# Plain fp32 products in place of split fp16 ones in a four-layer kernel, and a decay matrix built by a scan

## The edit

The products of q, k, v, out, wout, the B-C pairs and the read-out of the state are done with fp32 operands, one matmul for three. Their high and low parts and the scale of 64 go away. fc1, fc2, z, the B, C and dt projections and both FFNs stay split. The weights of these fp32 products are loaded straight to where they are used; wout is scaled by norm_w in place on ScalarE. The decay matrix is no longer exp of a segment sum: ScalarE takes one small exponential of the steps, with -200 added in the first row of each chunk so that the scan starts afresh at each head, TensorE spreads the steps of each head over 128 partitions by an fp32 transpose of a broadcast column (four for each group), and VectorE runs a scan that multiplies by the step and adds 1 where the entry of the diagonal stands. GpSimd's mask is gone. The state has two buffers in fp32. All four step lists and the order of the weight loads (fc1, wout, fc2, dn1, up1) are new.

```diff
-    "wk": (KD, D, False, WS), "wv": (KD, D, False, WS), "wq": (KD, D, False, WS), "wo": (KD, D, False, WS),
...
+DIRECT = {"wk": (KD, D), "wv": (KD, D), "wq": (KD, D), "wo": (KD, D), "wout": (KI, D)}
...
+            def token_rows32(dst, which, act32, w, needs):
+
+                nk = DIRECT[w][0]
+                for k in range(nk):
+                    needs(k)
+                    for j, i in enumerate(which):
+                        last = mm(dst[:, j * D:(j + 1) * D], act32[:, k, tile_tokens(i)], direct[w][:, k, :],
+                                  start=k == 0 and j == 0, stop=k == nk - 1, skip_group_check=True)
+                return last
...
-                    pe.wait_ge(xl_done, h + 1)
+                    pe.wait_ge(xt_in[h], 16)
                     if h == 0:
-                        pe.wait_ge(lo_done[f"w{which}"], 1)
-                    ready(channel_tiles(dst, [(f"w{which}", m * P) for m in range(KD)], xh, xl, tokens(h)), name)
+                        pe.wait_ge(w_in[f"w{which}"], 16)
+                    for m in range(KD):
+                        for k in range(KD):
+                            last = mm(dst[:, m * HT:(m + 1) * HT], direct[f"w{which}"][:, k, m * P:(m + 1) * P],
+                                      xt[:, k, tokens(h)], start=m == 0 and k == 0, stop=k == KD - 1,
+                                      skip_group_check=True)
+                    ready(last, name)
...
-            def seg(c):
+            def spread(c):
+
+                pe.wait_ge(step_done, c // TPH + 1)
                 for g in range(NG):
-                    name = f"seg{c}_{g}"
+                    name = f"spread{c}_{g}"
                     dst = fill(name)
-                    group = slice(g * GH, (g + 1) * GH)
-                    if c == 0:
-                        pe.wait_ge(masks, 5)
-                    pe.wait_ge(Rh_done, c * NG + g + 1)
-                    mm(dst[:], after16[:], Rh[:, c % 2, group, :], start=True, stop=False)
-                    pe.wait_ge(Rl_done, c * NG + g + 1)
-                    ready(mm(dst[:], after16[:], Rl[:, c % 2, group, :], start=False, stop=True), name)
+                    for j in range(GH):
+                        of_head = step[:, c, g * GH + j:g * GH + j + 1].to_broadcast([P, P])
+                        last = nc.tensor.transpose(dst[:, j * P:(j + 1) * P], of_head, ident[:])
+                    ready(last, name)
...
-                    ready(three(dst[:], bch[part, 0, tile_tokens(c)], bcl[part, 0, tile_tokens(c)],
-                                bch[part, 1:, tile_tokens(c)], bcl[part, 1:, tile_tokens(c)], True, True), name)
+                    ready(mm(dst[:], bc32[part, 0, tile_tokens(c)], bc32[part, 1:, tile_tokens(c)], start=True, stop=True),
+                          name)
...
-                    last = three(d4[:, :, j, :], bch[:, 1 + j, tile_tokens(c)], bcl[:, 1 + j, tile_tokens(c)],
-                                 sth[:, :, j, :], stl[:, :, j, :], j == 0, j == GH - 1)
+                    last = mm(d4[:, :, j, :], bc32[:, 1 + j, tile_tokens(c)], st[:, (c - 1) % 2, :, j, :], start=j == 0,
+                              stop=j == GH - 1, skip_group_check=True)
...
-                ready(token_rows(dst, tiles(h), ygh, ygl, "wout", lambda k: pe.wait_ge(ygl_done, (h + 1) * TPH)), f"wout{h}")
+                pe.wait_ge(wout_done, 1)
+                pe.wait_ge(ygt_done, (h + 1) * TPH)
+                ready(token_rows32(dst, tiles(h), ygt, "wout", lambda k: None), f"wout{h}")
...
+            def steps_out(h):
+                c = slice(h * TPH, (h + 1) * TPH)
+                act.wait_ge(masks, 5)
+                act.wait_ge(a_done, 2 * (h + 1))
+                nc.scalar.activation(step[:, c, :], aexp[:, c, :], ACT.Exp, bias=heads_off[:]).then_inc(step_done, 1)
...
-                v.tensor_copy(vhh[:, :, tokens(h)], vh32[:, :, tokens(h)]).then_inc(vhh_done, 1)
-                dve.wait_ge(vhh_done, h + 1)
-                low(vhl[:, :, tokens(h)], vh32[:, :, tokens(h)], vhh[:, :, tokens(h)]).then_inc(vhl_done, 1)
...
-                    v.tensor_tensor(Rl[:, c % 2, group, :], al[:, c, group].unsqueeze(2).to_broadcast([P, GH, P]),
-                                    upto16[:].unsqueeze(1).to_broadcast([P, GH, P]), ALU.mult).then_inc(Rl_done, 1)
+                    src = filled(dve, f"spread{c}_{g}")
+                    v.tensor_tensor_scan(E[:, c, g * GH:(g + 1) * GH, :].rearrange("p h t -> p (h t)"), src[:],
+                                         entries[:], 0.0, ALU.mult, ALU.add).then_inc(E_done, 1)
...
-                    g.affine_select(out=e, in_=e, pattern=[[0, GH], [1, P]], compare_op=ALU.is_ge, fill=0.0, base=0,
-                                    channel_multiplier=-1).then_inc(Em_done, 1)
```

More of the change, by code:

```diff
@@ L50 @@
 DECAY_FLOOR = -110.0
+HEADS_OFF = -200.0
 SSM_DENOM = float(D) ** 0.5 / S
@@ L101 @@
     "pe": [
[1 row of a table removed]
[1 row of a table added]
         ("up0", 0, 1), ("out", 1), ("up0", 0, 2), ("up0", 0, 3), ("restsum", 0), ("branch", 0), ("tr", 1),
[1 row of a table removed]
[1 row of a table added]
         ("up0", 1, 4), ("up0", 1, 5), ("hs", 0), ("down0", 1), ("join", 0), ("small", 0), ("bc", 0, 0), ("z", 0),
[5 rows of a table removed]
[L111 to L114, removed]
[1 row of a table added]
+        ("decays", 0), ("spread", 0), ("decays", 1), ("spread", 1), ("pairs", 0), ("bc", 1, 2), ("ds", 0),
[3 rows of a table added]
+        ("turned", 2), ("fc2", 1), ("turned", 3), ("restsum", 1), ("tq", 0), ("wout", 1), ("branch", 1),
[3 rows of a table added]
     ],
     "act": [
[9 rows of a table removed]
-        ("z", 3), ("exph", 3), ("seg", 2), ("decays", 1), ("seg", 3), ("silu", 0), ("silu", 1), ("silu", 2),
[4 rows of a table removed]
[12 rows of a table added]
         ("up1", 0, 4), ("uph1", 0, 4), ("uph1", 0, 5), ("up1", 0, 5), ("up1", 1, 0), ("up1", 1, 1), ("uph1", 1, 1),
[1 row of a table removed]
[1 row of a table added]
         ("uph1", 1, 5),
@@ L135 @@
     "dve": [
[7 rows of a table removed]
-        ("hs", 0), ("up0", 1, 5), ("hsl", 0), ("sum0", 1), ("stats", "ffn0", 1), ("small", 0), ("hat", 1), ("dtr", 0),
[3 rows of a table removed]
-        ("lo", "fc1", 3), ("stl", 0), ("state", 1), ("pairs", 2), ("fc1", 0), ("fc1", 1), ("pairs", 3), ("stl", 1),
[3 rows of a table removed]
-        ("lo", "up1", 4), ("fc2", 0), ("turned", 3), ("sumy", 0), ("stats", "ssm", 0), ("fc2", 1), ("ynorm", 0),
-        ("exact", 1), ("sumy", 1), ("tq", 0), ("stats", "ssm", 1), ("up1", 0, 0), ("ynorm", 1), ("up1", 0, 1),
[3 rows of a table removed]
-        ("last", 1), ("last", 2), ("last", 3),
[3 rows of a table added]
+        ("lo", "wssm", 0), ("res", 1), ("stats", "attn", 1), ("up0", 0, 2), ("exact", 0), ("xa", 1), ("up0", 0, 3),
[5 rows of a table added]
+        ("state", 0), ("pairs", 1), ("spread", 2), ("state", 1), ("y", 0), ("pairs", 2), ("fc1", 0), ("y", 1),
[3 rows of a table added]
+        ("stats", "ssm", 0), ("ynorm", 0), ("exact", 1), ("tq", 0), ("fc2", 1), ("sumy", 1), ("stats", "ssm", 1),
[3 rows of a table added]
+        ("sum1", 3), ("stats", "ffn1", 2), ("stats", "ffn1", 3), ("last", 2), ("last", 3),
     ],
@@ L159 @@
         ("res", 0), ("uph0", 0, 1), ("uph0", 0, 2), ("res", 1), ("uph0", 0, 3), ("uph0", 0, 4), ("uph0", 0, 5),
[L160 to L166, removed]
[2 rows of a table added]
+        ("xdt", 2), ("xdt", 3), ("gate", 0), ("xw", 2), ("gate", 1), ("dx", 3), ("rms", 0), ("gate", 2), ("x2", 0),
[3 rows of a table added]
     ],
 }
-HIGHS, FLOATS = ([step[1] for step in STEPS["act"] if step[0] == kind] for kind in ("hi", "float"))
+HIGHS = [step[1] for step in STEPS["act"] if step[0] == "hi"]
 FILLS = {
@@ L176 @@
     "bc": lambda h, j: [f"bc{h}_{j}"], "decays": lambda h: [f"cum{h}"],
-    "seg": lambda c: [f"seg{c}_{g}" for g in range(NG)], "pairs": lambda c: [f"pairs{c}_{g}" for g in range(NG)],
+    "spread": lambda c: [f"spread{c}_{g}" for g in range(NG)], "pairs": lambda c: [f"pairs{c}_{g}" for g in range(NG)],
     "yi": lambda c: [f"yi{c}"], "yx": lambda c: [f"yx{c}"], "ds": lambda c: [f"ds{c}"],
@@ L201, in build @@
         full = [sem(f"full{i}") for i in range(NBANKS)]
-        attn_w = [sb(f"attn_w_{part}", [P, 4, KD, D], F16) for part in ("hi", "lo")]
+        attn_w, wout_fc2 = sb("attn_w", [P, 4 * KD * D]), sb("wout_fc2", [P, (KI + KF) * D])
         ffn0_w = sb("ffn0_w", [P, 2 * (KD * NUP * P + KH * D)], F16)
         hi, lo = {}, {}
-        for j, n in enumerate(("wk", "wv", "wq", "wo")):
-            hi[n], lo[n] = (attn_w[part][:, j] for part in range(2))
+        direct, at = {}, 0
+        for n in ("wk", "wv", "wq", "wo"):
+            direct[n] = attn_w[:, at:at + KD * D].rearrange("p (k c) -> p k c", k=KD)
+            at += KD * D
+        direct["wout"] = wout_fc2[:, 0:KI * D].rearrange("p (k c) -> p k c", k=KI)
         at = 0
@@ L239, in build @@
         upto, after = sb("upto", [P, P]), sb("after", [P, P])
```

(199 more changed lines are left out.)

86 lines of the change are left out of this document (28 added, 58 removed), and 78 rows, old and new, of the table STEPS.

## What the kernel has to compute

```python
# x: (8, 512, 256) fp32
q, k, v = x @ Wq.T, x @ Wk.T, x @ Wv.T
attn = (q * jnp.cumsum(k * v, axis=-2) * denom) @ Wo.T
x = layernorm(x + attn)
x = layernorm(x + qlinear(silu(qlinear(x, gate)) * qlinear(x, up), down))   # HID = 704
# Mamba2: 8 heads of 64, state 64, per token t
hs = layernorm(x) * ln_w + ln_b
z, xb, B, C, dt = split(hs @ W_in); dt = softplus(dt + dt_bias); dA = exp(-dt * exp(A_log))
state = state * dA_t + (dt_t * x_t) B_t;  y_t = state C_t + D * x_t
yg = y * silu(z);  yn = yg * rsqrt(mean(yg * yg) + EPS) * norm_w
x = layernorm(x + yn @ W_out + gelu(hs @ fc1_w + fc1_b) @ fc2_w + fc2_b + x)
x = layernorm(x + (silu(x @ gate_w.T * gate_s) * (x @ up_w.T * up_s)) @ down_w.T * down_s)
```

## Where the time went without the edit

| | before |
|---|---|
| median of 3 runs | 150.25 us |
| the profiled execution's own time | 150.13 us |
| its span on the slowest core | 148.3 us |
| TensorE busy | 121.4 us (82%), 904 matmuls |
| VectorE busy | 119.5 us (81%), 276 instructions |
| ScalarE busy | 98.1 us (66%), 188 instructions |
| GpSimd busy | 57.5 us (39%), 84 instructions |
| chain that ended last, by engine | TensorE 38%, VectorE 29%, ScalarE 15%, issue 11% |
| ScalarE, Rh (32 of 128x128) | 9.8 us |
| ScalarE, exponential of the segment sums (8 of 128x512) | 4.3 us |
| GpSimd, mask of the decay matrix (8 of 128x512) | 6.0 us |
| TensorE, fp32 transposes of yy (16 of 128x128) | 2.5 us |
| TensorE, the two segment-sum matmuls (16 of 128x512) | 6.1 us |
| VectorE, low parts of the x-side of wout (4 of 128x512) | 2.7 us |

### Its profile

How to read it: one execution, slowest core, us unless ns; L and a number is a source line. 1 busy time by engine, 2 the same in 40 slices (tenths; PEclk the granted TensorE clock), 3 DMA queues, 4 the chain that set the end, 5 groups by cost and what they waited for, 6 DMA issues and landing times.

```text
span 148.3 us, 2656 instructions; the slowest of 8 cores (145.5 to 148.3 us)
## 1 busy us (share of the span) xinstructions
PE 121.4 (82%) x904; PEld 90.1 (61%) x904; DVE 119.5 (81%) x276; ACT 98.1 (66%) x188; POOL 57.5 (39%) x84
## 2 busy tenths in 40 slices
PE   6499409995995659999999999997989987999810
PEld 4378307784784447665663766576968765878600
DVE  0359897877988986689799799999799985579793
ACT  3372638299867942989999976997926661776300
POOL 7000020015526240003999994660183611356521
PEclk9959985799999999999999999999999996999985
DMA  3999999961000000000000296000000000000103
GB/s 97 222 323 312 281 336 202 314 208 57 0 4 2 0 4 4 0 0 0 4 2 2 76 273 256 0 0 0 0 7 0 0 0 4 0 0 2 35 9 106
DMA packets 3984, 11.66 MB, mean 79 GB/s; under 512 B 512, under 2 KB 2048, under 8 KB 3584
## 3 DMA queue, kind: packets, MB, share of 16 engines
q1 hardware_dynamic: 3968, 11.44, 25.4%
HBM read 10.92 MB, written 0.52 MB: 77 GB/s over the span
## 4 chain that ended last, share of the span: by engine, by line
PE 38%; DVE 29%; ACT 15%; issue 11%; DMA 3%; POOL 1%; POOLq 0%; SPq 0%; DVEq 0%; ACTq 0%
PE bank L428 30%; DVE up_lo L907 3%; DVE h L1003 3%; DMA early<-in_xt 3%; DVE ffn_w L893 2%; DVE st L1138 2%; ACT sg L755 2%; ACT stage_a L727 2%; PE bank L477 2%; DVE early L893 1%; PE bank L579 1%; DVE yy L1153 1%; ACT hh L771 1%; PE bank L596 1%; DVE bank L1158 1%
## 5 line engine op out<-in xcount | busy, mean ns | idle before, releaser
L1250 POOL TENSOR_TENSOR hl<-h,hh 128x256 f16<-128x256 f32 x20 | 14.3, 720 | 27.5 <-ACT hh L771 27.4
L1003 DVE SCALAR_TENSOR_TENSOR h<-bank,cols,sg 128x256 f32<-128x256 f32 (+1 forms) x24 | 11.3, 482 | 5.6 <-ACT sg L755 2.9
L755 ACT ACTIVATE sg<-bank,cols 128x256 f32<-128x256 f32 x20 | 9.2, 473 | 8.7 <-PE bank L428 8.4
L428 PE MATMUL bank<-th,ffn_w 128*128 128x256 f16 x60 | 13.0, 290 | 0.2 <-DVE tl L893 0.2
L428 PE MATMUL bank<-th,up_hi 128*128 128x256 f16 x44 | 11.4, 299 | 1.6 <-DVE tl L893 1.6
L428 PE MATMUL bank<-early,attn_w_hi 128*128 128x256 f16 x48 | 10.8, 330 | 2.0 <-DVE early L893 2.0
L428 PE MATMUL bank<-fc_hi,ffn_w 128*128 128x256 f16 x64 | 10.8, 272 | 0.8 <-issue 0.8
L1284 POOL TENSOR_SCALAR_AFFINE_SELECT decay<-decay 128x512 f32<-128x512 f32 x8 | 6.0, 772 | 14.1 <-ACT decay L841 14.1
L428 PE MATMUL bank<-tl,up_hi 128*128 128x256 f16 x44 | 11.4, 299 | 0.0
L428 PE MATMUL bank<-tl,ffn_w 128*128 128x256 f16 x44 | 11.2, 285 | 0.0
L833 ACT ACTIVATE Rh<-upto,ah 128x128 f16<-128x128 f16 x32 | 9.8, 402 | 0.0
(11 more groups left out here) (218 smaller groups left out, 408.0 us busy)
## 6 DMA issues: line engine op xcount, KB each, us to landing
stage_c<-in_dn SPq DMA_DIRECT2D x2, 768.0 KB, 11.9
stage_a<-in_up SPq DMA_DIRECT2D x1, 1408.0 KB, 8.6
stage_b<-in_fc SPq DMA_DIRECT2D x1, 1024.0 KB, 16.0
stage_a<-in_fc SPq DMA_DIRECT2D x1, 1024.0 KB, 7.1
stage_a<-in_up0b SPq DMA_DIRECT2D x1, 896.0 KB, 10.6
decay<-in_wssm SPq DMA_DIRECT2D x1, 776.0 KB, 15.5
early<-in_xt SPq DMA_DIRECT2D x2, 256.0 KB, 5.0
stage_a<-in_up0a SPq DMA_DIRECT2D x1, 512.0 KB, 6.8
```

The source lines that it names most:

```text
L428: op = mm(dst, left, right, start=first and n == 0, stop=last and n == len(pairs) - 1, skip_group_check=True)
L755: nc.scalar.activation(sg[:, q % 2, :], src[:, 0:HT], ACT.Silu, scale=scale[:, 2 * p:2 * p + 1]).then_inc(f["sg"], 1)
L1003: v.scalar_tensor_tensor(out=h32[p0:P, q % 2, :], in0=src[p0:P, c0:c0 + HT], scalar=scale[p0:P, t:t + 1], in1=sg[p0:P, q % 2, :], op0=ALU. ...
L1250: g.tensor_tensor(hl[:, p, tokens(h)], h32[:, q % 2, :], hh[:, p, tokens(h)], ALU.subtract).then_inc(f["hl"], 1)
```

## On the chip

New time over old: 1.087, so slower.

The change makes the kernel slower: 163.39 us (163.08 to 164.35, 4 runs) against 150.28 us, a ratio of 1.087 with a 95% interval of 1.081 to 1.093. In a second set of runs it took 163.79 us, a ratio of 1.090 (1.082 to 1.098).

What follows compares the result with a forecast made beforehand. No engine bounds the whole kernel; TensorE, VectorE and ScalarE are nearly full in the Mamba2 part. 2.4 + 1.5 + 6 - 3 gives 7 to 8 us less, 1 more from ScalarE: 141.5 us, range 136 to 147.

Steps and rivals of the forecast that it cites:

- The conversions saved at the start: Start of the kernel: conversions before the first product and before out, and two low parts, leave the chain, 2.4 us together.
- the reordered weights of the first FFN: First FFN: reordered weight conversions should give 1 to 2 us more, entered in the sum as 1.5.
- VectorE's relief: From 85 us on: VectorE's net 12 us less work is worth about 6 us.
- 1 us of ScalarE's: Whole span: ScalarE loses about 20 us of work, worth 1 us more off the time.
- 3 us of added TensorE work: Fp32 products and transposes add some 8 us to TensorE, of which 3 us lie on the path.
- the start's 3.9 us: Start and first FFN together: 2.4 us from removed conversions and 1.5 us from reordered weight conversions.
- The case named for a slower kernel: All 8 us of TensorE's added work on the path, only 2.4 us won: about 155.5 us; chance of slower 0.07.

## Review

### Why the prediction was wrong

**The main cause: the clock.** The sum took all of TensorE's work at the full clock that the profile before showed, and named added work as the only way to a slower kernel. The measured cause of the slowdown is that the fp32 products of q, k, v and out, on real data, bring TensorE's granted clock down to 0.81 at about 11 us, and it does not come back to 1.00 before the end. With these products fed zeros and everything else kept, the changed kernel took 148.7 us instead of 163.4. With them alone put back to split fp16 it took 150.0 us at the median, and 4 of 48 core records had the low clock instead of 62 of 64 (a core record is one core in one run, low with a mean under 0.86). In the kernel before with nothing but these products in fp32, 16 of 48 had it. Within one execution of the changed kernel, with only TensorE's first steps put back in the order of before, four cores at a clock of 0.80 to 0.81 took 161.5 to 164.1 us and four at 0.96 to 0.97 took 144.4 to 145.7.

The Trainium skill has this as a peak-current limiter, in "TensorE: Matmul & The Clock Gate", section "Seeing it yourself": 13/16 of the clock once three cores of a die run dense matmuls, not tripped by all-zero operands. The trace agrees with the level, 0.81, and the run on zeros with the dependence on data; that current is the cause was not measured here. By that rule a stretch of 361 matmuls that took 52.7 us without a gap at full clock would take 52.7 × 16/13 = 64.9 us, an estimate from that page; the trace has 63.4.

**Where the clock costs the time.** Hardly at the start. The Mamba2 part began at 53.1 us on the slowest core after the change and at 51.7 before, because the first two layers also wait for conversions and DMA. From there to the start of the last layer's up product it took 80.9 us on all eight cores, against 67.7 at the full clock (all eight cores of the run on zeros, and four of the execution with two clocks). The part on the slowest core before, on the slowest core with zeros and on the slowest core after, in this order (length; PE, PEld, DVE, ACT, POOL busy; clock; DMA share; GB/s):

```profile
51.72:123.30 71.58, 65.65 (x487) 45.99 (x487) 64.19 (x135) 55.09 (x115) 35.22 (x41) 1.00 0.10 33
...
52.74:120.40 67.66, 67.31 (x467) 50.45 (x468) 53.75 (x109) 42.76 (x76) 26.43 (x33) 1.00 0.06 23
...
53.07:133.95 80.88, 80.88 (x467) 58.01 (x468) 53.91 (x109) 42.77 (x76) 25.45 (x33) 0.81 0.05 19
```

The relief of the other engines makes it worse: with ScalarE, VectorE and GpSimd out of the way TensorE has no idle time left in which a slower clock could hide. In the kernel before with only q, k, v and out in fp32, the same part took 78.0 us on the two cores with the low clock and 69.8 on cores without it, 8.1 us more; in the changed kernel the low clock costs it 13.2 us.

**The conversions saved at the start: right in size, lost on the way.** The forecast took 2.4 us for the removed conversions of q, k, v and out and 1.5 for the reordered weights of the first FFN. Attention's first sum began at 14.8 us with zeros, at full clock, against 17.4 before. But the check on the first FFN's weights, which needs their low parts and three passes of ScalarE over them, ran at 33.6 us where it had run at 33.5 (over all cores, 32.1 to 33.6 against 31.7 to 33.5), and the Mamba2 part began at 50.0 to 52.8 us instead of 51.1 to 51.8. The weights of the down product reach ScalarE at 20 to 21 us in both kernels; in the new order VectorE also waits for their first low part before it can finish the operand of the first up product. In the run on zeros:

```profile
22.50 0.69 DVE L888 SCALAR_TENSOR_TENSOR ffn_w<-stage_c,ffn_w 128x512 f16<-128x512 int32 x1 [2.51 <-ACT ffn_w L714]
23.11 0.68 DVE L880 TENSOR_TENSOR tl<-bank,th 128x512 f16<-128x512 f32 x1
```

VectorE stood idle for 2.51 us in front of that low part, and the operand's own low part came behind it. No run moved that step, so how much of the loss is its doing stays open.

**The Mamba2 part: net right, and at its floor.** The sum put 6 us of VectorE's relief and 1 us of ScalarE's on the path and 3 us of added TensorE work against them, 4 us net. At full clock the part from the Mamba2 input to the last layer's up product went from 71.6 us (71.1 to 71.6 over the cores) to 67.7, so that net held, by offsetting terms that did not hold. TensorE's own work in it rose by 1.7 us, from 65.65 to 67.31 us busy, where the sum had some 8 us added in all and 3 on the path; and what was won was not the worth of a faster VectorE but TensorE's idle time, 5.9 us before and 0.4 with zeros. From 60 to 120 us TensorE was busy for 57.05 us before on one core and for 59.65 with zeros, while VectorE went from 55.97 to 48.51 and ScalarE from 49.99 to 39.62. There is nothing more to win from those two. The chain of waits on a core at full clock, of the changed kernel with TensorE's first steps in the order of before, shows TensorE handing the path to itself all the way (start us, us, what):

```profile
59.58 6.73 PE bank L422 x48
...
100.74 5.24 PE bank L422 x48
105.98 1.73 PE bank L605 x16
107.71 0.95 PE bank L615 x8
108.66 0.44 PE bank L644 x4
109.10 5.24 PE bank L422 x48
```

**The tail.** The sum had nothing for it. From the last layer's first product to the end the slowest core took 25.0 us before and 26.2 with zeros, 1.2 us given back; over all cores it was 23.4 to 25.3 before and 25.1 to 26.3 at full clock after.

So at full clock the gain is 1.6 us (148.7 against 150.3; 2.2 against the 150.9 of the kernel before beside it), not 8.8: of the start's 3.9 us next to nothing arrived, the tail gave some back, and the forecast time stood 0.9 us below what its own terms add up to. The low clock then took 14.7 us (163.4 against 148.7). The case named for a slower kernel, 155.5 us by 8 us of added TensorE work, had the right engine by the wrong mechanism: at full clock TensorE's busy time over the whole span went from 118.0 to 122.1 us over the cores to 122.1 to 125.2, and that kernel was still a little faster than before.

### What to carry to other kernels

When a change moves a kernel that runs on all cores to fp32 matmuls in a tight row, count TensorE's time twice, at 1.00 and at 0.81, and ask in which stretch it is already the bound: there a clock of 0.81 cost 20% (80.9 us for 67.3 of TensorE work). Read the clock of each core before anything else, and where two groups of cores of one execution differ in it, use them as a ready-made comparison. Relieving the other engines is worth no more than TensorE's idle time in that stretch, and an early gain was worth next to nothing here, where the next wait on weights had not moved with it.

### What the runs showed of the hardware

- In the changed kernel TensorE took the 0.81 level at about 11 us and did not come back to 1.00, through stretches of split fp16 that ran at 1.00 when the first products had been fed zeros. In these runs early work thus decides the clock of later work.
- Close work, most of it split fp16 and some of it fp32, does not bring it here as a rule: with zeros in attention, core 0 had TensorE busy for 59.65 of 60 us at 1.00 while the other cores did the same work. The Trainium skill, "TensorE: Matmul & The Clock Gate", section "Seeing it yourself", advises to budget 1.95 GHz for sustained dense matmul on all cores; here the kernel before had its cores near that speed in 10 of 144 core records only.
- The level goes by pairs of neighbouring cores (0 and 1, 2 and 3, and so on), not by whole dies: in one execution cores 2 and 3 had 0.795 and 0.808 while 0 and 1 of the same die had 0.971 and 0.964. That section of the Trainium skill speaks of the whole die; here the measurement decides.
- How surely it falls, by core records with a mean clock under 0.86: kernel before 10 of 144, the change with split attention 4 of 48, fp32 attention alone in the old kernel 16 of 48, the change with TensorE's first steps in the old order 30 of 40, the change 62 of 64, the change on zeros 0 of 16. Why the same four fp32 products bring it in a third of the records in the old kernel and in nearly all in the new one is not settled; the other orders of the first 20 us differ, and their part was only tried in TensorE's first steps. The runs with split attention, with zeros and with fp32 attention alone were on one chip, the second set of the changed kernel and the one with the old first steps on another, so a part of the chip in these shares is not ruled out.
- Fp32 matmuls of 64 rows and 512 columns took 0.53 us each in a pair at full clock (1.06 us for the two), those of 128 rows 0.86. An overlap of the two halves of the rows would fit; it was not tried.
